# Weight quantisation of a 4-bit MLP: two matrices moved beside the preceding MLP, on GpSimd and VectorE

## The diff under test

The maximum, scale and reciprocal of the gate and up matrices (`w_stat`) go to VectorE inside the loop of the first MLP; the ratio and the rounding (`w_quant`) go to GpSimd, which takes one multiplication for the ratio and four operations (a maximum, an addition, a subtraction, a multiplication) for the rounding in place of VectorE's three; the magnitude (`w_mag`) stays with ScalarE and stands behind its relus of chunks 2 and 5. The loops of this MLP on ScalarE and VectorE, rolled before, are written out; TensorE's stays rolled. Behind barrier 3, VectorE quantises the down matrix alone, and the aggregation of the moments stands between its ratio and its rounding. The tiles are transposed in the order gate, up, down. Two small loads further on share a semaphore.

```diff
--- before.py
+++ after.py
@@ -339,7 +339,7 @@
         ln = [sem(f"moments{n}") for n in range(4)]
         rs = [sem(f"rstd{n}") for n in range(4)]
         ml = sems("m", "weights up relu split down res")
-        fw = sems("fw", "zero ratio mag quant wt hi less lo")
+        fw = sems("fw", "zero stat ratio mag quant wt hi less lo")
         fs_ = sems("f", "xnorm xmag hmag xscaled xq xt xhi xl xlo gate gu silu prod scaled hq ht hthi hl htlo down res")
         rt = sems("r", "const xn xt full logit logits_out gates prob both rank spread picked rows meta")
         mo = sems("e", "hi weights xt xhi xlo up h ht bias relu split down y acc")
...
@@ -369,8 +369,13 @@
             return eng.tensor_tensor(d, bcast(src, 1, 8), bcast(k_mask[:, :], 2, M), ALU.mult)
 
 
-        W_LOW = 4 + len(FI)
-        W_ORDER = [(0, g) for g in range(4)] + [(2, g) for g in range(len(FI))] + [(1, g) for g in range(4)]
+        W_LOW = 8
+        W_ORDER = [(n, g) for n in range(2) for g in range(4)] + [(2, g) for g in range(len(FI))]
+
+        def w_parts(n):
+
+            cols = 2 * INTER if n == 2 else W4
+            return w4[:, n, 0:cols], w4_a[:, n, 0:cols], w4_s[:, n, :, 0:cols // BLK]
 
         def w_tile(n, g, at):
 
...
@@ -691,27 +696,33 @@
                     wait(dve, ml["res"], t + 1)
                     moments(t)
 
+            def f_stat(v, s):
+
+                ch.link(dve.tensor_reduce(s[:, 0], v.rearrange("p (g k) -> p g k", k=BLK), AX.X, ALU.max, apply_absolute_value=True))
+                ch.link(dve.tensor_scalar(s[:, 0], s[:, 0], 1.0 / 6.0, 1e-12, ALU.mult, ALU.max))
+                return dve.reciprocal(s[:, 1], s[:, 0])
+
+            def w_stat(n):
+                dve.wait_ge(ld[("gu", "up")[n]], 32)
+                w, a, sc = w_parts(n)
+                f_stat(w, sc).then_inc(fw["stat"], 1)
+
             mlp_split(0, 0)
-            per = 12
-            with dve.Fori(0, 3) as i:
-                ch.loop(i, per)
-                for k in range(2):
-                    mlp_split(2 * i + k + 1, 1 - k)
-                    mlp_residual(2 * i + k)
-            ch.end(3, per)
-            mlp_split(7, 1)
-            mlp_residual(6)
-            mlp_residual(7)
+            dve.wait_ge(fw["zero"], 1)
+            w_stat(0)
+            for c in range(TILES // 2):
+                if c + 1 < TILES // 2:
+                    mlp_split(c + 1, (c + 1) % 2)
+                mlp_residual(c)
+                if c == 2:
+                    w_stat(1)
             barrier(dve, 3)
-            aggregate(1)
 
 
             def f_ratio(v, a, s):
 
                 vb = v.rearrange("p (g k) -> p g k", k=BLK)
-                ch.link(dve.tensor_reduce(s[:, 0], vb, AX.X, ALU.max, apply_absolute_value=True))
-                ch.link(dve.tensor_scalar(s[:, 0], s[:, 0], 1.0 / 6.0, 1e-12, ALU.mult, ALU.max))
-                ch.link(dve.reciprocal(s[:, 1], s[:, 0]))
+                ch.link(f_stat(v, s))
                 return dve.scalar_tensor_tensor(out=a.rearrange("p (g k) -> p g k", k=BLK), in0=vb, scalar=TIES_DOWN,
                                                 in1=bcast(s[:, 1], 2, BLK), op0=ALU.mult, op1=ALU.mult)
 
...
@@ -722,31 +733,16 @@
                 return dve.scalar_tensor_tensor(out=v.rearrange("p (g k) -> p g k", k=BLK), in0=a.rearrange("p (g k) -> p g k", k=BLK),
                                                 scalar=-1.0, in1=bcast(s[:, 0], 2, BLK), op0=ALU.mult, op1=ALU.mult)
 
-            def w_parts(n):
-
-                cols = 2 * INTER if n == 2 else W4
-                return w4[:, n, 0:cols], w4_a[:, n, 0:cols], w4_s[:, n, :, 0:cols // BLK]
-
-            def w_ratio(n):
-                dve.wait_ge(ld[("gu", "up", "d")[n]], 16 if n == 2 else 32)
-                f_ratio(*w_parts(n)).then_inc(fw["ratio"], 1)
-
-            def w_round(n, k):
-                w, a, sc = w_parts(n)
-                dve.wait_ge(fw["mag"], k + 1)
-                f_round(w, a, w, sc).then_inc(fw["quant"], 1)
-
-            dve.wait_ge(fw["zero"], 1)
-            w_ratio(0)
-            w_ratio(2)
-            w_round(0, 0)
-            w_ratio(1)
-            w_round(2, 1)
-            w_round(1, 2)
+            dve.wait_ge(ld["d"], 16)
+            w, a, sc = w_parts(2)
+            f_ratio(w, a, sc).then_inc(fw["ratio"], 1)
+            aggregate(1)
+            dve.wait_ge(fw["mag"], 3)
+            f_round(w, a, w, sc).then_inc(fw["quant"], 1)
             for at in range(W_LOW, len(W_ORDER)):
                 dve.wait_ge(fw["hi"], at + 1)
                 (hi, lo), src = w_tile(*W_ORDER[at], at)
-                dve.tensor_tensor(lo, src, two_parts(hi), ALU.subtract)
+                dve.tensor_tensor(lo, src, two_parts(hi), ALU.subtract).then_inc(fw["lo"], 1)
             barrier(dve, 4)
 
 
...
@@ -1050,6 +1046,23 @@
             for n in range(2):
                 ins = pool.memset(w4[INTER % P:, n, W4 - D:], 0.0)
             ins.then_inc(fw["zero"], 1)
+            pool.wait_ge(fw["zero"], 1)
+
+            def w_quant(n):
+
+                w, a, sc = w_parts(n)
+                blocks = lambda v: v.rearrange("p (g k) -> p g k", k=BLK)
+                pool.wait_ge(fw["stat"], n + 1)
+                ch.link(pool.tensor_scalar(sc[:, 1], sc[:, 1], TIES_DOWN, None, ALU.mult))
+                pool.tensor_tensor(blocks(a), blocks(w), bcast(sc[:, 1], 2, BLK), ALU.mult).then_inc(fw["ratio"], 1)
+                pool.wait_ge(fw["mag"], n + 1)
+                ch.link(pool.tensor_scalar(w, w, MAGIC, None, ALU.max))
+                ch.link(pool.tensor_tensor(a, a, w, ALU.add))
+                ch.link(pool.tensor_tensor(a, a, w, ALU.subtract))
+                pool.tensor_tensor(blocks(w), blocks(a), bcast(sc[:, 0], 2, BLK), ALU.mult).then_inc(fw["quant"], 1)
+
+            for n in range(2):
+                w_quant(n)
             barrier(pool, 3)
             inverse_deviation(1)
             pool.wait_ge(rs[1], 1)
...
@@ -1232,14 +1245,16 @@
                     if f % 2:
                         ins.then_inc(ml["relu"], 1)
 
-            with act.Fori(0, 4) as i:
-                relu(2 * i, 0)
-                relu(2 * i + 1, 1)
+            def w_mag(n):
+                act.wait_ge(fw["ratio"], n + 1)
+                w, a, sc = w_parts(n)
+                act.activation(w, a, ACT.Abs, scale=ABOVE).then_inc(fw["mag"], 1)
+
+            for c in range(TILES // 2):
+                relu(c, c % 2)
+                if c in (2, 5):
+                    w_mag(c // 3)
             barrier(act, 3)
-            def w_mag(n, k):
-                act.wait_ge(fw["ratio"], k + 1)
-                cols = 2 * INTER if n == 2 else W4
-                act.activation(w4[:, n, 0:cols], w4_a[:, n, 0:cols], ACT.Abs, scale=ABOVE).then_inc(fw["mag"], 1)
 
             def w_high(at):
                 act.wait_ge(fw["wt"], at + 1)
...
@@ -1251,19 +1266,15 @@
                 (hi, lo), src = w_tile(*W_ORDER[at], at)
                 act.activation(lo, src, ACT.Copy).then_inc(fw["lo"], 1)
 
-            w_mag(0, 0)
-            w_mag(2, 1)
             w_high(0)
-            for at in range(1, 4):
+            for at in range(1, W_LOW):
                 w_high(at)
                 w_low(at - 1)
-            w_low(3)
-            w_mag(1, 2)
-            w_high(4)
-            for at in range(5, len(W_ORDER)):
+                if at == 4:
+                    w_mag(2)
+            w_low(W_LOW - 1)
+            for at in range(W_LOW, len(W_ORDER)):
                 w_high(at)
-                if at <= W_LOW:
-                    w_low(at - 1)
             barrier(act, 4)
 
             def f_normalise(p):
...
@@ -1629,7 +1640,7 @@
 
             def w_transpose(at):
                 n, g = W_ORDER[at]
-                pe.wait_ge(fw["quant"], (1, 3, 2)[n])
+                pe.wait_ge(fw["quant"], n + 1)
                 if at >= 4:
                     pe.wait_ge(fw["lo"], at - 3)
                 if n == 2:
...
```

More of the change, by code:

```diff
@@ L315, in build @@
         ld = {n: sem(f"ld_{n}") for n in
-              "const x0 x1 ctx k v q w1 w2 bias gu up d wg rank eb".split()}
+              "const x0 x1 ctx k v q w1 w2 bias gu up d gate eb".split()}
         stored = sem("stored")
@@ L443, in _ @@
             barrier(sp, 6)
-            sp.dma_start(wg_e[:, :, :], I["L1_ffn_gate"].rearrange("(k p) e -> p k e", p=P)).then_inc(ld["wg"], 16)
-            sp.dma_start(rank[:, :], I["c_rank"]).then_inc(ld["rank"], 16)
+            sp.dma_start(wg_e[:, :, :], I["L1_ffn_gate"].rearrange("(k p) e -> p k e", p=P)).then_inc(ld["gate"], 16)
+            sp.dma_start(rank[:, :], I["c_rank"]).then_inc(ld["gate"], 16)
             sp.dma_start(eb1[:, :, :], I["L1_ffn_b1_cols"].rearrange("p (e f) -> p e f", f=FH)).then_inc(ld["eb"], 16)
@@ L829, in _ @@
             dve.wait_ge(rt["logit"], TILES)
-            dve.wait_ge(ld["rank"], 16)
+            dve.wait_ge(ld["gate"], 32)
             E3 = lambda a: a[:, :, :]
@@ L1772, in _ @@
                 if t == 1:
```

(2 more changed lines are left out.)

## The computation

```python
def fp4_quant_dequant(x):                      # blocks of 16 along the last dimension
    xb = x.reshape(shape[:-1] + (shape[-1] // 16, 16))
    scale = jnp.maximum(jnp.max(jnp.abs(xb), axis=-1, keepdims=True) / 6.0, 1e-12)
    xn = xb / scale
    idx = jnp.searchsorted(_MID, jnp.abs(xn))  # _GRID = 0, .5, 1, 1.5, 2, 3, 4, 6
    q = _GRID[idx] * jnp.sign(xn) * scale
    return q.reshape(shape)

def fp4_linear(x, w):
    return jnp.einsum('bsk,nk->bsn', fp4_quant_dequant(x), fp4_quant_dequant(w))

def _L0_ffn_ref(x, w_gate, w_up, w_down):      # 704 x 256, 704 x 256, 256 x 704
    h = jax.nn.silu(fp4_linear(x, w_gate)) * fp4_linear(x, w_up)
    return fp4_linear(h, w_down)

# x: 2 x 1024 x 256, ctx_768: 2 x 77 x 192, 16 heads
x = x + tanh(g_xattn[0]) * _L0_xattn_ref(_layernorm(x), ctx_768, ...)  # ends in relu(out @ W1 + b1) @ W2 + b2
x = x + tanh(g_ffn[0]) * _L0_ffn_ref(_layernorm(x), w_gate, w_up, w_down)
x = x + tanh(g_xattn[1]) * _L1_xattn_ref(_layernorm(x), ctx_768, mask, ...)
x = x + tanh(g_ffn[1]) * _L1_ffn_ref(_layernorm(x), ...)               # mixture of 8 experts, top 2
```

## Baseline

| what | value |
|---|---|
| time, median of 3 | 722.7 us (722.56 to 724.39) |
| profiled execution: span | 722.9 us |
| TensorE (PE) busy | 588.9 us, 81% |
| VectorE (DVE) busy | 529.4 us, 73% |
| ScalarE (ACT) busy | 344.7 us, 48% |
| GpSimd (POOL) busy | 272.9 us, 38% |

### Its profile

One profiled execution on the slowest core, in us unless ns is written; L12 is line 12 of the kernel. 1 busy time (PEld: TensorE's weight loads), 2 busy tenths in 40 slices (PEclk: granted clock), 3 DMA queues, 4 the chain that ended last, 5 costly groups with the idle time before them and its releaser, 6 DMA issues.

```text
span 722.9 us, 15609 instructions
## 1 busy us (share of the span) xinstructions
PE 588.9 (81%) x5546; PEld 522.2 (72%) x5546; DVE 529.4 (73%) x1114; ACT 344.7 (48%) x869; POOL 272.9 (38%) x282
## 2 busy tenths in 40 slices
PE   5569999899527899999975899998824999999950
PEld 4268999699513778888864799997622899999940
DVE  6668888578995699999883688987588455445537
ACT  3646676432125444454432567765320655555520
POOL 2757777700200000000010368887323455555420
PEclk9569999999855899999997799999955999999995
DMA  8010000030000000000000400000480222222229
GB/s 236 25 44 2 2 3 2 8 115 0 1 0 0 1 1 1 1 1 1 0 1 22 155 2 3 2 3 1 149 319 22 64 77 78 78 74 82 67 80 306
DMA packets 27731, 36.69 MB, mean 51 GB/s; under 512 B 4156, under 2 KB 22397, under 8 KB 27530
## 3 DMA queue, kind: packets, MB, share of 16 engines
q1 hardware_dynamic: 23914, 25.48, 11.0%
q0 software_dynamic: 3744, 10.23, 4.6%
HBM read 26.39 MB, written 9.31 MB: 49 GB/s over the span
## 4 chain that ended last, share of the span: by engine, by line
PE 35%; DVE 22%; issue 4%; DMA 2%; ACT 2%; POOL 1%; SPq 1%; POOLq 0%; DVEq 0%; ACTq 0%
PE ps L1422 9%; PE ps L1423 8%; PE ps L1424 8%; PE ps L1537 3%; PE ps L1826 2%; PE ps L1522 2%; DVE fhs L712 2%; DVE fh L770 2%; DVE x_sb L949 2%; DVE fha L721 1%; DVE fh L722 1%; DVE fha L720 1%; PE ps L1803 1%; DVE fhs L714 1%; DMA el_w<-in_L_ffn_W_dram 1%
## 5 line engine op out<-in xcount | busy, mean ns | idle before, releaser
L979 POOL TENSOR_TENSOR rstd<-mv,eps_col 128x4 f32<-128x4 f32 (+3 forms) x9 | 1.8, 203 | 258.9 <-DVE mv L489 258.9
L1016 POOL TENSOR_TENSOR p_lo<-prob,p_hi 128x616 f16<-128x616 f32 x64 | 87.2, 1363 | 4.0
L478 DVE CAST ehT_hi<-ehid 128x512 fp32r<-128x512 f32 x39 | 16.7, 427 | 61.9 <-ACT ehid L1399 61.9
L1010 POOL CAST p_hi<-prob 128x616 f16<-128x616 f32 x64 | 44.6, 697 | 44.6 <-ACT prob L1171 44.5
L1080 POOL DMA_INDIRECT y_rows<-rn,dst_row x39 | 38.7, 991 | 55.9 <-DVE rn L930 55.9
L1171 ACT ACTIVATE prob<-prob 128x616 f32<-128x616 f32 x64 | 45.9, 718 | 27.5 <-DVE prob L602 27.5
L1179 ACT ACTIVATE pT<-ps 128x512 f32<-128x512 f32 (+1 forms) x96 | 46.7, 521 | 24.0 <-PE ps L1522 23.9
L602 DVE TENSOR_TENSOR prob<-ps,smax 128x308 f32<-128x308 f32 x128 | 55.3, 473 | 2.2
L1076 POOL DMA_INDIRECT rn<-x_rows,src_row x39 | 39.6, 1016 | 36.9 <-DVE dst_row L895 25.3
L597 DVE TENSOR_REDUCE smax<-ps 128x8 f32<-128x616 f32 x64 | 50.5, 789 | 0.7 <-PE ps L1424 0.7
L1385 ACT ACTIVATE eh<-ps 128x512 f32<-128x512 f32 x39 | 23.3, 597 | 55.2 <-PE ps L1424 55.2
(11 more groups left out here) (299 smaller groups left out, 2001.3 us busy)
## 6 DMA issues: line engine op xcount, KB each, us to landing
el_w<-in_L_ffn_W_dram SPq DMA_DIRECT2D x16, 512.0 KB, 7.8
eh_w<-y_rows SPq DMA_DIRECT2D x16, 256.0 KB, 6.0
x_sb<-in_x_dram SPq DMA_DIRECT2D x4, 512.0 KB, 7.8
x_rows<-rn SPq DMA_DIRECT2D x4, 512.0 KB, 9.9
out_dram<-x_sb SPq DMA_DIRECT2D x16, 128.0 KB, 4.0
stage<-in_L_xattn_W_dram SPq DMA_DIRECT2D x2, 512.0 KB, 3.9
eb<-in_L_ffn_b_dram SPq DMA_DIRECT2D x1, 1024.0 KB, 9.2
w<-in_L_ffn_w_down_dram SPq DMA_DIRECT2D x1, 704.0 KB, 6.1
```

Source lines behind the costliest of these rows:

```text
L1010: pool.tensor_copy(p_hi[:, t % 2, c], prob[:, t % 2, c]).then_inc(s["hi"], 1)
L1016: pool.tensor_tensor(p_lo[:, t % 2, c], prob[:, t % 2, c], p_hi[:, t % 2, c], ALU.subtract).then_inc(s["lo"], 1)
```

## On the chip

Change in run time: +1.1%.

| | before | after |
|---|---|---|
| time, median | 723.06 us (722.56 to 724.39) | 731.98 us (730.98 to 734.49) |
| ratio, 95% interval | | 1.0112 (1.0083 to 1.0142): slower by 1.1% |
| profiled execution: span | 722.9 us | 729.2 us |
| DVE busy / POOL busy | 529.4 / 272.9 us | 543.8 / 309.6 us |

The prediction said 704.7 us (700 to 711). The time went up by 8.9 us instead of down by 18.

What follows compares the result with a forecast made beforehand. VectorE's weight quantisation between the first and the quantised MLP was taken as the path: 37.5 us there fall to 17.5, 2 us come back in the MLP, so 722.7 - 20.0 + 2 = 704.7 us, range 700 to 711.

Steps and rivals of the forecast that it cites:

- VectorE's arithmetic is the path behind the MLP's barrier, and 37.5 us shrink to 17.5: Between first and quantised MLP: VectorE's weight quantisation alone bounds the time; leaving only down there removes 20.0 us.
- The down tiles and the last low part of up: Behind the barrier, after down's rounding: six tiles about 6.5 us, the queued low part of up half a us.
- The two statistics (maximum, scale and reciprocal of the blocks) nearly fill VectorE in the MLP: First MLP: VectorE, busy 8.79 us in 10, gets two statistics of 2.7 us each and nearly fills.
- GpSimd needs 16 us a matrix, 32 in all, and then ends with the MLP: First MLP: GpSimd's gate and up work, 32 us plus waits for ScalarE, ends near 192 if gate lands near 150.
- The multiplications: GpSimd in the first MLP: among four binary operations per matrix, about 3.5 us each, from 2.375 us for 1024 columns.
- the maximum: GpSimd's rounding in the first MLP: one maximum per matrix, about 1.6 us, from 1.04 us for 1024 columns.
- GpSimd's work costs GpSimd's own time, and the MLP grows by 2 us: First MLP: 2 us added for what comes back there, with GpSimd's 32 us ending near the MLP's end.
- The way to a loss that had been named: First MLP: GpSimd's blocked operations double to 64 us beside VectorE, barrier moves over 20 us, about 727 us; slower 0.03.

## Looking back

### Why the prediction was wrong

**The main cause.** While one of GpSimd's operations of 1536 columns runs, a VectorE operation that copies or scales from SBUF (the core's on-chip memory) to SBUF, or reads both of its tensors from SBUF, does not end before GpSimd's is done, or nearly done. GpSimd's ten such operations last 34.4 us together, and each of them held one of VectorE's splits in high and low part or additions to the residual in the first MLP. These took 28.7 us more than before (for instance a copy of 0.43 us took 3.96), VectorE was already busy for 8.3 to 8.8 us in 10 there, and so the MLP ended 28.5 us later and more than used up the 22.5 us saved behind it. With GpSimd's ten operations (and the rounding they do) left out and all else kept, the MLP ended at 192.05 us, as before the change, and the kernel was 2.9% faster than the one before it (ratio 0.9706, 0.9649 to 0.9763). With all the work kept and VectorE's splits and additions fed from PSUM (the memory that TensorE's matmuls write), the MLP was over by 194.8 us and the kernel was 1.9% faster (0.9812, 0.9779 to 0.9845); the same operands in the kernel before the change made no difference (1.0016, 0.9992 to 1.0040).

The Trainium skill, page "SBUF — State Buffer", section "Who interferes with whom", states this rule: GpSimd shares a pair of SBUF ports with VectorE, a VectorE operation with two SBUF inputs contends with a GpSimd one that reads SBUF, one in a 2-port mode (copies, casts, scalar operations from SBUF) contends with any, and "the other fully blocks". The traces agree in both classes: the cast from 0.43 to 3.96 us, the subtraction of two SBUF tiles from 0.69 to 3.84. They agree too on what the page exempts: the moments stayed at 0.43 us and the update with one operand in PSUM at 0.47. They do not agree where the maximum was cut into pieces of 384 columns: there a copy from SBUF to SBUF of 0.41 us ran inside a piece of 1.18 us, unheld, and the measurement decides.

Step by step:

- *VectorE's arithmetic is the path behind the MLP's barrier, and 37.5 us shrink to 17.5.* Right, and the saving a little small: 22.5 us went instead of 20.0. The down tiles and the last low part of up took 4.4 us (231.25 to 235.64) where 7.0 had been put down; the four tiles that the estimate was scaled from had taken 4.9.
- *The two statistics (maximum, scale and reciprocal of the blocks) nearly fill VectorE in the MLP.* Right: with GpSimd's work left out VectorE was busy for 42.3 of 49 us in the MLP (38.3 before), and the MLP ended at the same time as before.
- *GpSimd needs 16 us a matrix, 32 in all, and then ends with the MLP.* The size was nearly right by luck. The multiplications took 2.9 to 3.0 us, not 3.5, the addition and subtraction 3.5 to 3.8, and the maximum 4.1 us, not 1.6: it had been scaled from a copy. Together 17.2 us a matrix. In the changed kernel GpSimd ended at 203.6 us; with VectorE's operands in PSUM it ended at 189.4, as had been forecast.
- *GpSimd's work costs GpSimd's own time, and the MLP grows by 2 us.* This is the step that failed. The sum let GpSimd's 32 us run free beside a VectorE that is busy for 8.8 us in 10, and put the wait of VectorE behind GpSimd at nothing; the MLP ended 28.5 us later. The way to a loss that had been named, GpSimd's operations taking double beside VectorE (about 727 us), did not occur, though the time came out near it: its operations took hardly longer beside VectorE's splits from SBUF than beside those from PSUM (the maximum 4.08 against 4.09 us, the addition 3.53 against 3.51, the subtraction 3.79 against 3.51). It was VectorE that waited.
- *The trace before warned, in a stage that the prediction did not read.* Through most of both attentions GpSimd works beside VectorE with no stretch; VectorE's operations there read their main operand from PSUM or, as the moments, one tile from SBUF. But in the experts' stage of the kernel before, VectorE subtracts two SBUF tiles beside GpSimd's copies, and there the wait stands in both directions:

```profile
522.56 2.29 DVE L825 TENSOR_TENSOR el_w<-el_w,eh_w 128x2048 fp32r<-128x2048 f32 x1 [3.38 <-POOL eh_w L1071]
523.43 3.17 POOL L1071 CAST eh_w<-el_w 128x2048 fp32r<-128x2048 f32 x1 [0.91 <-DMA el_w<-in_L_ffn_W_dram]
526.55 1.89 POOL L1071 CAST eh_w<-el_w 128x2048 fp32r<-128x2048 f32 x1
526.63 3.95 DVE L825 TENSOR_TENSOR el_w<-el_w,eh_w 128x2048 fp32r<-128x2048 f32 x1 [1.78 <-POOL eh_w L1071]
530.50 2.28 DVE L825 TENSOR_TENSOR el_w<-el_w,eh_w 128x2048 fp32r<-128x2048 f32 x1
```

The copy that began while VectorE's subtraction ran took 3.17 us instead of 1.89; the subtraction that began 0.08 us behind a copy took 3.95 instead of 2.28. Whichever engine began first kept the other waiting. The splits and additions of the MLP, `hT_hi<-hid`, `hT_lo<-hid,hT_hi` and `x_sb<-x_sb,upd`, name only SBUF tiles, as this subtraction does.

Cutting GpSimd's operations into four shortened each wait (the longest copy 1.24 us instead of 3.96) and made the kernel 1.1% faster than the one before the change (0.9894, 0.9862 to 0.9927), still well behind the kernel with the PSUM operands.

What stays open: in one of the ten pairs VectorE's addition ended 0.6 us before the maximum that held it (160.29 against 160.88 us), and twelve splits and additions passed beside the short pieces of the maximum with 0.4 us of waiting in all. GpSimd's ends in the profile are rough, and no run tells when exactly it lets go. Nor was it tried to move the splits alone or the residual alone to PSUM.

### What to carry to other kernels

Before work is given to an idle GpSimd, list what VectorE runs in that stretch by where its operands lie: here copies from SBUF to SBUF, a scaling by constants (0.21 us, held to 2.52) and operations on two SBUF tiles stopped until the end of a long GpSimd operation, while reductions and moments of one tile and operations with one tensor in PSUM did not. If VectorE is near full, count GpSimd's time as VectorE's, unless the operands can be moved to PSUM (here a copy then costs 0.68 us instead of 0.43); if they can't be, short GpSimd operations lose less than long ones. A VectorE operation whose duration is several times that of its twins of the same shape, with no idle time before it, is such a wait. Look for such twins in the whole trace before the change, in the stages too that the change does not touch.

### What the runs showed of the hardware that was not expected

- A GpSimd maximum with a constant over 128x1536 float32 takes 4.08 us, 2.7 ns for a column, where a GpSimd copy of 128x1024 takes 1.04, 1.0 ns for a column. It is not a wait on VectorE: with VectorE's operands in PSUM it takes 4.09. The Trainium skill, page "GPSIMD Engine Reference", section "4.1 Engine selection", calls an elementwise operation with one input roughly line-rate; the copy agrees (VectorE takes 1.75 us for a reduction of 1536 columns, 1.1 ns for a column), the maximum with 4.1 us doesn't, and the measurement decides.
- A GpSimd operation of two dense tensors of 1536 columns takes 3.51 us, one whose second tensor is a scale repeated over 16 columns 2.82 us (both with VectorE's operands in PSUM).
- One VectorE operation gets through behind each GpSimd operation, even where the next GpSimd operation follows within 0.1 us: in the changed kernel ten GpSimd operations held ten VectorE operations, each once.
- The wait goes both ways: a GpSimd copy of 128x2048 that began while VectorE subtracted two SBUF tiles took 3.17 us instead of 1.89 in the kernel before.
- TensorE's granted clock was lower behind its waits on VectorE: 1.00 from 180 to 190 us (the upper of its levels, 2.4 GHz), then 11.2 us without work, then 0.50 from 205.07 to 209.10 us (the lower level, 1.2 GHz), where the down products took 0.41 us in place of 0.28.
